# A windowed-attention and routed-experts kernel: new prologue by halves and chunks, new order on every engine

## The chip, the cores and the metric

The kernel runs on one core of a Trainium2 chip. The metric is the device time of one launch in microseconds (us). The engines are TensorE (PE), VectorE (DVE), ScalarE (ACT) and GpSimd (POOL); SyncE (SP) issues all DMAs. Each engine runs its own instructions strictly in order and waits on semaphores, so an instruction that waits holds up everything behind it on its engine. A line such as L653 is a line of the kernel before.

## The reference, cut to what matters

```
x: (8 sequences, 256 tokens, 128);  xn = layernorm(x)
attention (16 heads of 8, window 128):
  g = xn @ Wg.T + bg;  v = xn @ Wv.T + bv
  corr = (g_i . g_j) / (|g_i| |g_j| + 1e-8), masked to the window, (corr + 1) / 2
  fitness = 1 / (denom * sum(1/denom)), denom = mean(corr) + 0.5
  out = (softmax(corr * fitness, masked) @ v) @ Wo.T + bo
experts: scores = softmax(xn @ Wg2), top 4 of 32, capacity 256 per expert
  y = sum over chosen experts of silu(xn @ W1) * (xn @ W3) @ W2 * weight, plus one shared expert
result = x + out + y
```

## The kernel before

There are 16 tiles of 128 tokens; four tiles (two sequences) make a chunk, so there are four chunks. The program has three parts.

The **prologue** takes all 16 tiles through each stage. DVE takes the statistics of all tiles (L681 to L694) and normalises the even tiles (L697); POOL normalises the odd ones (L490). PE turns them (L958), ACT copies them out as `xT` and as a rounded high part `x_hi` (L578, L579), POOL makes the low part `x_lo` (L502). PE projects genes and routing logits (L973) and values (L980). DVE adds the gene bias, squares and sums per head (L707 to L714). DVE then does the routing choice for all tokens (L719 to L743), and only behind it the norms of the genes (L747 to L750), `unit_genes(0)` for the first chunk (L757 to L762) and, behind PE and ACT, `unit_low(0)` (L768). Expert weights are loaded in six pieces through two staging buffers, each rounded by ACT (`split`, L566) and its rest taken by POOL (`piece_rest`, L496).

SP stores the logarithms of the norms (L368), then the first chunk's unit genes (`plane_store`, L374), waits until they have landed, and loads them back as `key_query` (six DMAs, L385); behind these stand the loads of `row_log`, the logarithms spread over all partitions (L405).

The **head** (`run(-1, head)`) starts the first chunk. The **loop** of three turns runs the rest of chunk c together with the start of chunk c+1; `last_turn` runs the rest of the last chunk. One engine's order in head and loop comes from the table `first_time`: each kind of step has a first time and a count, its k-th step is spaced evenly over 16 slots, and all are sorted by time; steps below `SLOTS_AHEAD` belong to the chunk ahead. The times only order one engine's own steps; between engines semaphores decide.

The steps that matter here, for each of 32 heads of a chunk: `score` (PE, two heads at once), `damp` (ACT, two Tanh instructions, L615 and L617), `window` (POOL, two selects, L535 and L537), `correlate` (DVE, L848), `square` (ACT, L641), and by groups `mix_corr` and `mix_square` (PE). For each sequence: `build` (DVE, L839 and L841: values with bias into the buffer that the mix reads, and `key_log`, the bias of Tanh), `plain`, `denominator` and `weigh` (DVE, L880 to L919), `attend` (PE, L1098), `attend_keep` (ACT, L656), `add_attended` (PE) and `add_keep` (DVE). For each of 17 expert pairs: `up1`, `up3` (PE, L1117 to L1119), `silu` (ACT, L653), `glu` (DVE, L869), `gate` (POOL, L546), `high` (ACT, L632), `low` (DVE, L824), `down` (PE). The banks of `up1` and `up3` are single: `up1` of pair k+1 waits for `silu` of pair k, and `silu` of k+1 for `glu` of k.

The routing gates are turned by PE (L1024), kept by ACT (L623), stored by SP (L411) and loaded back as rows (L421).

Of the kernel before, what the change touches and what calls it, by code (L numbers as in the profile page):

```python
# [5 lines left out]
P = 128  # L6


def windowed_attention_and_routed_experts(nc, tokens_in, project_in, bias_in, out_bias_in, attn_out_in,
# [11 lines left out]
    ALU = mybir.AluOpType  # L21
# [15 lines left out]
    QUAD = 4  # L37
# [16 lines left out]
    with ctx:  # L54
# [35 lines left out]
        def cut(high, low, source, bounds):  # L90
            for a, b in zip(bounds, bounds[1:]):
                yield tuple(buf[:, a:b].rearrange("p a b c -> p (a b c)" if len(buf.shape) == 4 else "p a b -> p (a b)")
                            for buf in (high, low, source))

        pieces = [*cut(up_hi, up_lo, up_in, [PAIRS * i // 4 for i in range(5)]),
                  *cut(down_hi, down_lo, down_in, [0, PAIRS // 2, PAIRS])]
        proj_b = sb("proj_b", [P, 2 * D])
# [23 lines left out]
        corr2_first = sb("corr2_0", [P, QUAD, BANDS * P])  # L121
# [25 lines left out]
        turned_log = early(plain[1], 1, 2 * P)[:, 0, :]  # L147
        proj_w = damp[T_RING - 1][:, :, :].rearrange("p a b -> p (a b)")[:, 0:PROJ]
        gene_w = early(plain[0], 1, GL)[:, 0, :]
        gene_b = early(plain[0], 1, D, at=GL)[:, 0, :]  # L150
        stats = early(sums[1], TILES, 6, at=TILES * (HEADS + 8))
# [13 lines left out]
        with ExitStack() as early_ctx:  # L165
            xn, genes, logits = (early_ctx.enter_context(nc.sbuf_tensor(name, [P, TILES, w], f32))
                                 for name, w in (("xn", D), ("genes", D), ("logits", EXPERTS)))
# [4 lines left out]
        corr2 = [corr2_first, sb("corr2_1", [P, QUAD, BANDS * P])]  # L172

        squares = xn
        unit = xn
# [3 lines left out]
        f_flat = row_log[0][:, :, :, :].rearrange("p a b c -> p (a b c)")  # L179
# [7 lines left out]
        fresh_row = f_flat[:, 0:512].rearrange("p (t e) -> p t e", e=EXPERTS)  # L187
# [3 lines left out]
        S = [S0, S1]  # L191

# [10 lines left out]
        SLOTS_AHEAD = 7  # L203
        first_time = {

            "score": (0.95, CHUNK_HEADS // 2),
            "mix_corr": (3.48, GROUPS),
            "mix_square": (3.59, GROUPS),
            "mix_turn": (6.90, OCTETS),
            "up1": (2.24, PAIRS),  # L210
            "up3": (2.60, PAIRS),
            "down": (6.23, PAIRS),
            "plain": (1.38, SEQS),
            "fit": (11.50, SEQS),
            "attend": (12.40, SEQS),
            "add_attended": (12.50, SEQS),
            "finish": (20.99, 1),

            "damp": (0.57, CHUNK_HEADS),
            "square": (2.39, CHUNK_HEADS),  # L220
            "silu": (3.29, PAIRS),
            "high": (5.22, PAIRS),
            "plain_keep": (2.47, SEQS),
            "attend_keep": (12.76, SEQS),
            "y_keep": (21.12, 1),

            "build": (1.11, SEQS),
            "correlate": (2.76, CHUNK_HEADS),
            "mix_keep": (7.54, OCTETS),
            "sum_keep": (8.60, OCTETS),  # L230
            "glu": (4.64, PAIRS),
            "low": (6.62, PAIRS),
            "denominator": (12.75, SEQS),
            "weigh": (13.50, SEQS),
            "add_keep": (13.95, SEQS),
            "finish_keep": (22.44, 1),

            "window": (0.60, CHUNK_HEADS),
            "gate": (3.54, PAIRS),
            "bias": (3.28, 1),  # L240

            "kq_next": (12.00, 1),
            "kq_load": (2.00, 1),
            "log_rows": (-3.67, GROUPS),
            "gate_rows": (0.25, PAIRS),
            "store": (19.78, 1),
# [3 lines left out]
        for kind, (first, count) in first_time.items():  # L250
            spacing = TURN / count * (0.93 if kind in pair_kinds else 1)
            for k in range(count):
                at = first + k * spacing
                if kind == "build" and k == 1:
                    at = 8.94
# [10 lines left out]
            (2.14, ("unit_genes", 0, 1)), (1.40, ("unit_turn", 0, 1)), (1.88, ("unit_high", 0, 1)),  # L266
            (2.85, ("unit_low", 0, 1)), (1.10, ("plane_store", 0, 1)),
            (3.54, ("unit_genes", 1, 1)), (2.80, ("unit_turn", 1, 1)), (3.28, ("unit_high", 1, 1)),
            (4.25, ("unit_low", 1, 1)), (2.20, ("plane_store", 1, 1)),
            (4.94, ("unit_genes", 2, 1)), (4.20, ("unit_turn", 2, 1)), (4.68, ("unit_high", 2, 1)),  # L270
            (5.65, ("unit_low", 2, 1)), (3.60, ("plane_store", 2, 1)),
            (1.21, ("expert_weights", 0, 1)), (2.48, ("expert_gates", 0, 1)),
            (2.68, ("gates_turn", 0, 1)), (3.83, ("gates_keep", 0, 1)), (0.67, ("gates_store", 0, 1)),
# [23 lines left out]
        up_ld = [sem(f"up_ld{i}") for i in range(2)]  # L297
# [23 lines left out]
        gates_stored, logs_stored = sem("gates_stored"), sem("logs_stored")  # L321
# [30 lines left out]
        def _(sp):  # L352
            for c in range(CHUNKS):
                q = slice(c * CHUNK_TILES, (c + 1) * CHUNK_TILES)
                sp.dma_start(x[:, q, :], tokens_in[:, q, :]).then_inc(x_in[c], 16)
# [832 lines left out]
```

## Time and profile before

| | |
|---|---|
| median of 3 runs | 393.48 us (393.12 to 394.43) |
| the profiled execution's own time | 393.49 us |
| its span, first to last instruction | 391.7 us |
| granted TensorE clock, mean | 0.909 |
| busy: PE, DVE, ACT, POOL | 299.9, 280.6, 246.7, 233.1 us |
| shares of the chain that ended last | PE 44%, DVE 22%, issue 11%, DMA 9% |
| DMA | 48.54 MB, 124 GB/s over the span |

The span is the time from the first to the last instruction in the trace; the 1.8 us between it and the execution's own time lie around it. A busy share is an average over prologue, head and loop, which have different limits. "Issue" is time in which the engine on the chain waited for nothing that the profile shows.

### The profile page before, as it was taken

The numbers are of one execution on the slowest core, as the hardware profiler recorded it, in microseconds if no ns is written. First come the engines' busy times: TensorE is split into PE (matmuls) and PEld (weight loads), VectorE is DVE, ScalarE is ACT, GpSimd is POOL, SyncE is SP. The second block draws the span as 40 slices with busy tenths as digits, with TensorE's granted clock in tenths as the row PEclk, the third lists the DMA queues.
The fourth block names the chain that finished last, engine by engine and source line by source line (L and its number), as shares of the span: only waits on it lengthen the run. The fifth ranks groups of instructions, "written<-read, shape, count | busy, mean of one in ns | idle before, by whom it ended". The sixth has DMA issues, their size and how long they took to land.

```text
span 391.7 us, 8441 instructions
## 1 busy us (share of the span) xinstructions
PE 299.9 (77%) x2204; PEld 203.7 (52%) x2204; DVE 280.6 (72%) x536; ACT 246.7 (63%) x574; POOL 233.1 (60%) x369
## 2 busy tenths in 40 slices
PE   0570213667699899879998997789989979998982
PEld 0570003544466576546675674546656746675651
DVE  4499965546459878746698786557987867789583
ACT  1273322654687679476967893858588939875830
POOL 8977221425577478355885792656766918775730
PEclk9997555688699899998999999989999999999996
DMA  6123216248754752823647546434554554645100
GB/s 196 54 61 113 80 68 174 55 136 227 191 147 114 190 125 77 237 73 95 153 109 200 138 88 208 110 92 131 123 165 134 134 161 132 153 114 115 56 0 27
DMA packets 30433, 48.54 MB, mean 124 GB/s; under 512 B 3776, under 2 KB 11200, under 8 KB 30400
## 3 DMA queue, kind: packets, MB, share of 16 engines
q1 hardware_dynamic: 30400, 48.20, 46.2%
q8 instruction: 9, 0.15, 0.2%
q14 instruction: 24, 0.20, 0.2%
HBM read 44.65 MB, written 3.54 MB: 123 GB/s over the span
## 4 chain that ended last, share of the span: by engine, by line
PE 44%; DVE 22%; issue 11%; DMA 9%; POOL 4%; ACT 4%; SPq 3%; DVEq 1%; ACTq 0%; POOLq 0%
PE H L1117 8%; PE U L1061 7%; PE H L1118 5%; PE H L1119 5%; DMA row_log<-logs_dram 4%; PE S L1038 3%; PE Y L1130 3%; DVE xT L869 3%; PE Y L1132 3%; PE Y L1131 3%; DMA up_stage<-gates_dram 2%; DVE xn L713 2%; DMA wo_b<-out_bias_in 2%; DVE corr L848 2%; PE TA L1074 1%
## 5 line engine op out<-in xcount | busy, mean ns | idle before, releaser
L546 POOL TENSOR_TENSOR xT<-xT,up_stage 128x512 f32<-128x512 f32 x64 | 93.1, 1454 | 82.2 <-DVE xT L869 68.4
L848 DVE SCALAR_TENSOR_TENSOR corr<-damp,S 128x384 f32<-128x384 f32 x128 | 66.4, 548 | 40.1 <-PE S L1040 19.2
L535 POOL TENSOR_SCALAR_AFFINE_SELECT damp<-damp 128x256 f32<-128x256 f32 x128 | 61.8, 483 | 44.9 <-ACT damp L617 44.4
L1117 PE MATMUL H<-x_hi,up_hi 128*128 (+1 forms) x136 | 67.1, 494 | 24.5 <-DVE xT L869 12.9
L615 ACT ACTIVATE damp<-row_log,key_log 128x256 f32<-128x256 f32 x128 | 64.1, 501 | 19.5 <-DMA row_log<-logs_dram 15.7
L641 ACT ACTIVATE corr<-corr 128x384 f32<-128x384 f32 x128 | 66.0, 516 | 6.4 <-DVE corr L848 6.0
L824 DVE TENSOR_TENSOR hidden_lo<-xT,hidden_hi 128x512 fp32r<-128x512 f32 x68 | 61.1, 898 | 2.8 <-ACT hidden_hi L632 1.1
L1118 PE MATMUL H<-x_lo,up_hi 128*128 (+1 forms) x136 | 56.4, 415 | 0.0
L869 DVE TENSOR_TENSOR xT<-xT,H 128x512 f32<-128x512 f32 x68 | 46.4, 682 | 13.8 <-ACT xT L653 6.3
L653 ACT ACTIVATE xT<-H 128x512 f32<-128x512 f32 x68 | 40.3, 593 | 25.2 <-DVE xT L869 14.3
L1119 PE MATMUL H<-x_hi,up_lo 128*128 (+1 forms) x136 | 56.2, 413 | 0.0
L1061 PE MATMUL U<-corr,v 128*32 128x256 f32 (+1 forms) x1024 | 51.7, 336 | 0.0
L617 ACT ACTIVATE damp<-row_log,key_log 128x128 f32<-128x128 f32 x128 | 50.2, 392 | 0.0
L1117 PEld LDWEIGHTS H<-x_hi,up_hi 128*128 128x128 f32 x136 | 26.4, 194 | 44.2 <-DVE xT L869 19.5
L537 POOL TENSOR_SCALAR_AFFINE_SELECT damp<-damp 128x128 f32<-128x128 f32 x128 | 46.1, 360 | 0.0
L632 ACT ACTIVATE hidden_hi<-xT 128x512 fp32r<-128x512 f32 x68 | 42.3, 623 | 2.0 <-POOL xT L546 2.0
L1061 PEld LDWEIGHTS U<-corr,v 128*32 128x32 f32 x1024 | 28.2, 111 | 24.4 <-issue 10.3
L1038 PE MATMUL S<-key_query 32*128 32x256 f32 x128 | 26.9, 396 | 16.6 <-DMA key_query<-planes_dram 11.5
L1038 PEld LDWEIGHTS S<-key_query 32*128 32x128 f32 x128 | 12.9, 189 | 37.7 <-issue 18.1
L1119 PEld LDWEIGHTS H<-x_hi,up_lo 128*128 128x128 f32 x136 | 27.3, 200 | 6.5
L656 ACT ACTIVATE outcome<-TB 128x256 f32<-128x256 f32 x8 | 3.1, 384 | 42.0 <-PE TB L1098 42.0
L1130 PE MATMUL Y<-hidden_hi,down_hi 128*128 128x512 f32 x68 | 29.2, 429 | 0.0
(148 smaller groups left out, 456.5 us busy)
## 6 DMA issues: line engine op xcount, KB each, us to landing
row_log<-logs_dram SPq DMA_DIRECT2D x32, 512.0 KB, 5.6
up_stage<-gates_dram SPq DMA_DIRECT2D x128, 128.0 KB, 4.7
key_query<-planes_dram SPq DMA_DIRECT2D x48, 128.0 KB, 3.4
planes_dram<-planes SPq DMA_DIRECT2D x4, 512.0 KB, 4.0
up_stage<-up_in SPq DMA_DIRECT2D x3, 512.0 KB, 7.6
x<-tokens_in SPq DMA_DIRECT2D x4, 256.0 KB, 4.0
tokens_out<-x SPq DMA_DIRECT2D x4, 256.0 KB, 2.4
up_stage<-up_in SPq DMA_DIRECT2D x1, 640.0 KB, 3.8
```

The lines of the kernel that those rows point to most:

```text
L535: nc.gpsimd.affine_select(out=t[:, 0:3:2, :], in_=t[:, 0:3:2, :], compare_op=ALU.is_ge, fill=outside, base=0, pattern=[[0, 2], [1, P]], ch ...
L546: nc.gpsimd.tensor_tensor(hidden[hidden_slot[k]], hidden[hidden_slot[k]], gate_row[slot][:, :], ALU.mult).then_inc(gated_done.sem, 1)
L615: nc.scalar.activation(damp[k % T_RING][:, 0:2, :], rows[:, :, h, :], ACT.Tanh, bias=key_log[s][:, 0, at:at + 1])
L641: nc.scalar.activation(corr2[g % 2][:, h, :], corr[g % 2][:, h, :], ACT.Square, scale=0.5).then_inc(squared2.sem, 1)
L824: nc.vector.tensor_tensor(hidden_lo[slot][:, :], hidden[slot][:, :], hidden_hi[slot][:, :].bitcast(f32), ALU.subtract).then_inc(low_done.s ...
L848: nc.vector.scalar_tensor_tensor(out=corr[g % 2][:, h, :], in0=damp[k % T_RING][:, :, :].rearrange("p a b -> p (a b)"), scalar=1.0, in1=S[ ...
L869: nc.vector.tensor_tensor(hidden[hidden_slot[k]], silu, H3[:, :], ALU.mult).then_inc(glu_done.sem, 1)
L1038: nc.tensor.matmul(S[i][:, 0:SEQ], keys[i][:, 0:P], queries[i], start=True, stop=True)
L1061: last = nc.tensor.matmul(U[h * COL_TILE:(h + 1) * COL_TILE, cols], pair, rhs, start=(power == 0 and t == 0 and side == 0), stop=(t == 1 a ...
L1117: nc.tensor.matmul(bank[:, :], up_hi[:, k, which, :], xs_hi, start=True, stop=False)
L1118: nc.tensor.matmul(bank[:, :], up_hi[:, k, which, :], xs_lo, start=False, stop=False)
L1119: nc.tensor.matmul(bank[:, :], up_lo[:, k, which, :], xs_hi, start=False, stop=True).then_inc(done.sem, 1)
```

## The change: prologue by halves and chunks, a new order in head and loop

- Statistics and normalisation run in two halves of eight tiles. The odd tiles move from POOL to ACT (`odd_rows`, Identity with scale and a `shift` that DVE makes); `x_lo` moves from POOL to DVE and is read from PSUM; the squares of the genes move from DVE to ACT. The turned tokens have four banks in place of two, the genes four in place of two.
- Norms, roots, logarithms and `unit_genes` are split into chunk 0 and the rest. Chunk 0's stand ahead of the routing choice; those of the rest become steps of the head (`rest_norms`, `rest_roots`, `rest_logs`, `rest_turn`, `rest_keep`, `rest_store`).
- The weights come in seven pieces, each into a place of its own, so that no load waits for an earlier piece; pieces 5 and 6 have their rest taken in the head.
- The value bias is folded into the output bias by one matrix product (`bias_turned`), so `build` no longer adds it; `build` moves from DVE to POOL as copies.
- `gates_turn` is PE's first step of the head; the routing's end stands ahead of the first `correlate` on DVE.
- `SLOTS_AHEAD` is 8 in place of 7, and all times of `first_time` are new. The order that follows around `weigh` and `attend_keep` of the first sequence is, on ACT, before: silu 10, damp 23, high 8, square 20, damp 24, **attend_keep**, square 21, silu 11; after: silu 10, plain_keep 1, damp 23, square 20, high 9, silu 11, damp 24, square 21, damp 25, square 22, **attend_keep**, high 10, silu 12. On DVE, before: sum_keep 1, low 7, denominator, correlate 20 and 21, glu 10, **weigh**, low 8, correlate 22; after: low 7, sum_keep 1, correlate 20 and 21, denominator, glu 10, low 8, **weigh**, correlate 22. On PE, before: mix_corr 4, down 6, fit, mix_square 4, up1 11, score 11, up3 11, down 7, **attend**, add_attended; after: down 6, fit, up1 11, mix_corr 4, mix_square 4, score 11, up3 11, down 7, **attend**, up1 12, score 12, add_attended. The second sequence is changed alike.
- ACT's order of the first steps of the head becomes: damp 0, rest_roots, damp 1, damp 2, gates_keep, damp 3, rest_logs, square 0, damp 4, square 1, silu 0. Before: damp 0 to 2, unit_high, damp 3, square 0, plain_keep, damp 4, square 1, damp 5, unit_high, silu 0.

```diff
-        SLOTS_AHEAD = 7
+        SLOTS_AHEAD = 8
...
-            "attend_keep": (12.76, SEQS),
+            "attend_keep": (13.65, SEQS),
...
-            "weigh": (13.50, SEQS),
+            "weigh": (12.76, SEQS),
...
+            def token_load(c):
...
+            token_load(0)
+            token_load(1)
             sp.dma_start(proj_w[:, :], project_in).then_inc(proj_in, 16)
+            sp.dma_start(gene_b0[:, :], bias_in[0:D].partition_broadcast(P)).then_inc(proj_in, 16)
+            token_load(2)
+            token_load(3)
+            for i, (_, _, source, stage) in enumerate(pieces):
+                sp.dma_start(stage, source).then_inc(w_in[i], 16)
...
             sp.wait_ge(logs_kept, 1)
+            logs_store(0, 64, 0, 0)
+            sp.wait_ge(logs_stored[0], 16)
...
+            for i in range(5):
                 piece_rest(i)
...
+                    if kind == "piece_rest":
+                        piece_rest(k)
+                    if kind == "build":
...
+                            nc.gpsimd.tensor_copy(dst, values[:, row, :].rearrange("p o (h s d) -> p (o h) s d", s=2, d=HD))
+                        nc.gpsimd.tensor_copy(key_log[s][:, :, :], half_log[:, rows, :]).then_inc(built.sem, 1)
...
+            root(0)
+            odd_rows(0)
+            keep_tokens(0)
+            root(1)
+            keep_tokens(1)
+            odd_rows(1)
+            keep_high(0)
+            keep_high(1)
+            keep_tokens(2)
+            square_genes(0)
+            keep_tokens(3)
+            keep_high(2)
+            gene_roots(0)
+            square_genes(1)
+            keep_high(3)
+            split(0)
+            gene_logs(0)
+            square_genes(2)
+            square_genes(3)
+            unit_high(0)
+            act.wait_ge(logs_turned, 1)
+            nc.scalar.activation(turned_log[0:64, 0, :], TB[0:64, 0:P], ACT.Copy).then_inc(logs_kept, 1)
             for q in range(CHUNKS):
+                keep_values(q)
+            for i in range(1, 5):
+                split(i)
             act.wait_ge(shifted, 1)
             nc.scalar.activation(prob, shifted_logits, ACT.Exp).then_inc(prob_ready, 1)
+            split(5)
+            split(6)
...
+            norm_rows(0)
+            norm_rows(1)
+            dve.wait_ge(ordered, 5)
+            keep_low(0)
+            keep_genes(0)
+            keep_low(1)
+            keep_genes(1)
+            sum_squares(0)
+            keep_low(2)
+            gene_norms(0)
+            unit_genes(0)
+            keep_genes(2)
+            keep_low(3)
+            keep_genes(3)
+            unit_low(0)
+            for q in range(1, CHUNKS):
+                sum_squares(q)
...
+            nc.vector.tensor_tensor(wo_b[:, :], H1[:, 0:D], wo_b[:, :], ALU.add).then_inc(out_bias, 1)
```

## Rows read from the trace of the kernel before

**Rows 1.** Busy time by stretches: start and end, length, busy by engine, clock, DMA.

```profile
0.00:66.00 66.00, 19.60 (x102) 16.18 (x102) 48.99 (x118) 20.51 (x30) 37.62 (x45) 0.75 0.35 107
...
156.19:232.28 76.09, 68.48 (x526) 46.02 (x526) 56.87 (x104) 55.78 (x137) 48.80 (x82) 0.98 0.54 135
```

**Rows 2.** The chain that ended last, prologue and head: start, length, what.

```profile
52.63 4.00 DMA planes_dram<-planes
...
60.69 5.28 DMA row_log<-logs_dram
...
81.03 2.06 DMA gates_dram<-y_sb
...
90.85 8.79 DMA row_log<-logs_dram
```

**Rows 3.** Timeline of ACT, prologue and head: start, length, instruction, idle before and releaser.

```profile
20.57 1.05 ACT L566 ACTIVATE up_hi<-up_stage 128x1024 fp32r<-128x1024 f32 x1
...
66.00 0.51 ACT L615 ACTIVATE damp<-row_log,key_log 128x256 f32<-128x256 f32 x1 [8.65 <-DMA row_log<-logs_dram]
...
75.47 1.28 ACT L653 ACT_TABLE_LOAD   x1
76.76 0.60 ACT L653 ACTIVATE xT<-H 128x512 f32<-128x512 f32 x1
...
86.26 0.60 ACT L573 ACTIVATE planes<-TA 128x512 fp32r<-128x512 f32 x1 [4.16 <-DMA planes_dram<-planes]
...
99.66 0.51 ACT L615 ACTIVATE damp<-row_log,key_log 128x256 f32<-128x256 f32 x1 [7.09 <-DMA row_log<-logs_dram]
...
103.58 0.58 ACT L653 ACTIVATE xT<-H 128x512 f32<-128x512 f32 x1
```

**Rows 4.** Timeline of DVE, prologue.

```profile
4.45 2.45 DVE L681 BATCH_NORM_STATS2 sums<-x 128x6 f32<-128x128 f32 x12 [4.45 <-DMA x<-tokens_in]
...
8.41 1.17 DVE L684 BATCH_NORM_AGGREGATE moments<-sums 128x2 f32<-128x6 f32 x16
...
11.20 2.14 DVE L697 TENSOR_SCALAR xn<-x,moments,rstd 128x128 f32<-128x128 f32 x8
...
33.23 1.57 DVE L719 MAX8 sums<-logits 128x8 f32<-128x32 f32 x16
...
35.56 2.74 DVE L723 TENSOR_TENSOR per_tile<-sums 128x16 f32<-128x16 f32 x1
...
38.23 0.41 DVE L726 TENSOR_SCALAR corr<-corr 128x512 f32<-128x512 f32 x1
...
43.45 0.43 DVE L743 TENSOR_TENSOR corr<-corr 128x512 bf16<-128x512 bf16 x1
...
51.84 0.69 DVE L768 TENSOR_TENSOR planes<-TA,planes 128x512 fp32r<-128x512 f32 x1 [1.84 <-ACT planes L573]
...
59.30 1.21 DVE L783 TENSOR_TENSOR_SCAN corr<-sums,Y 128x512 f32<-128x512 f32 x1
...
62.32 1.03 DVE L793 TENSOR_TENSOR outcome<-corr 128x512 f32<-128x512 f32 x1
```

**Rows 5.** Timeline of POOL, prologue.

```profile
10.58 0.47 POOL L485 COPY plain<-damp 128x64 f32<-128x64 f32 x2 [1.25 <-DMA wo_b<-out_bias_in]
...
11.60 6.64 POOL L490 TENSOR_SCALAR xn<-x,moments,rstd 128x128 f32<-128x128 f32 x8
...
35.00 3.27 POOL L496 TENSOR_TENSOR up_lo<-up_stage,up_hi 128x1280 fp32r<-128x1280 f32 x1 [1.28 <-ACT up_hi L566]
```

**Rows 6.** Timeline of PE: a turn in the prologue, an attend in the loop.

```profile
50.06 1.12 PE L998 MATMUL TA<-ident,xn 128*128 128x128 f32 x4 [3.82 <-DVE xn L762]
...
207.85 0.44 PE L1098 MATMUL TB<-ident,outcome 128*128 128x128 f32 x2 [1.06 <-DVE outcome L919]
```

**Rows 7.** From the page's costliest groups: busy, mean ns of one, idle before, releaser.

```profile
L656 ACT ACTIVATE outcome<-TB 128x256 f32<-128x256 f32 x8 | 3.1, 384 | 42.0 <-PE TB L1098 42.0
```

**Rows 8.** Timeline of ACT in the loop.

```profile
243.71 0.38 ACT L656 ACTIVATE outcome<-TB 128x256 f32<-128x256 f32 x1 [5.73 <-PE TB L1098]
```

More of the change, by code:

```diff
@@ L86, in windowed_attention_and_routed_experts @@
         down_lo = sb("down_lo", [P, PAIRS, D], f32r)
[L90 to L97, printed above, removed]
+        gene_b0 = sb("gene_b0", [P, D])
+        value_b = sb("value_b", [P, 1])
         wo = sb("wo", [P, D])
@@ new lines, in windowed_attention_and_routed_experts @@
+            "score": (0.31, CHUNK_HEADS // 2),
+            "mix_corr": (3.27, GROUPS),
+            "mix_square": (3.27, GROUPS),
+            "mix_turn": (6.26, OCTETS),
+            "up1": (1.56, PAIRS),
+            "up3": (2.03, PAIRS),
+            "down": (5.57, PAIRS),
+            "plain": (2.19, SEQS),
+            "fit": (11.07, SEQS),
+            "attend": (12.06, SEQS),
+            "add_attended": (12.42, SEQS),
+            "finish": (21.66, 1),
+            "damp": (1.09, CHUNK_HEADS),
@@ new lines, in windowed_attention_and_routed_experts @@
+            "square": (2.63, CHUNK_HEADS),
+            "silu": (3.43, PAIRS),
+            "high": (5.08, PAIRS),
+            "plain_keep": (4.45, SEQS),
+            "attend_keep": (13.65, SEQS),
+            "y_keep": (21.80, 1),
+            "build": (2.37, SEQS),
+            "correlate": (1.92, CHUNK_HEADS),
+            "mix_keep": (6.77, OCTETS),
+            "sum_keep": (7.81, OCTETS),
+            "glu": (3.57, PAIRS),
+            "low": (5.54, PAIRS),
+            "denominator": (12.31, SEQS),
@@ L265, in windowed_attention_and_routed_experts @@
         head_only = [
[L266 to L273, printed above, removed]
+            (0.00, ("expert_weights", 0, 1)),
+            (0.07, ("gates_turn", 0, 1)),
+            (0.10, ("expert_gates", 0, 1)),
+            (0.13, ("piece_rest", 5, 1)),
+            (0.55, ("gates_store", 0, 1)),
+            (0.72, ("rest_norms", 0, 1)),
+            (1.17, ("piece_rest", 6, 1)),
+            (1.25, ("rest_roots", 0, 1)),
+            (1.84, ("rest_turn", 0, 1)),
+            (2.22, ("gates_keep", 0, 1)),
+            (2.48, ("rest_store", 0, 1)),
+            (2.62, ("rest_logs", 0, 1)),
+            (3.18, ("unit_turn", 0, 1)),
+            (3.33, ("unit_turn", 1, 1)),
+            (3.43, ("plane_store", 0, 1)),
+            (3.50, ("unit_genes", 0, 1)),
+            (4.18, ("unit_genes", 1, 1)),
+            (4.25, ("rest_keep", 0, 1)),
+            (4.75, ("unit_low", 0, 1)),
+            (4.93, ("unit_high", 0, 1)),
+            (5.28, ("unit_high", 1, 1)),
+            (5.43, ("unit_turn", 2, 1)),
+            (6.07, ("unit_low", 1, 1)),
+            (6.32, ("unit_genes", 2, 1)),
+            (6.98, ("unit_low", 2, 1)),
+            (7.10, ("plane_store", 2, 1)),
+            (7.25, ("unit_high", 2, 1)),
+            (7.99, ("plane_store", 1, 1)),
         ]
@@ L591, in _ @@
-            act.wait_ge(logged, 1)
-            nc.scalar.activation(half_log[:, :, :], norm[:, :, :], ACT.Copy, scale=0.5).then_inc(half_ready, 1)
-            split(CHUNKS)
-            act.wait_ge(logs_turned, 1)
-            nc.scalar.activation(turned_log[:, :], TB[:, 0:2 * P], ACT.Copy).then_inc(logs_kept, 1)
-            unit_high(0)
-            for i in range(CHUNKS + 1, len(pieces)):
-                split(i)
+            split(5)
+            split(6)
             for count in (damped, squared2, silu_done, high_done, y_kept):
@@ L812, in run @@
                         unit_low(k + 1)
+                    if kind == "rest_norms":
+                        gene_norms(1)
                     if kind == "expert_weights":
```

452 lines of the change are left out of this document (246 added, 206 removed).

## The prediction

> **What bounds the kernel now.** I read the busy time by stretches first, then the chain of waits, then each engine's timeline in the prologue, and last ACT's waits in the loop. Up to 66.0 us no head of attention has started, and PE is busy 19.6 of 66 us; a turn of the loop takes 76.09 us with PE busy 68.5 [rows 1]. So the two parts have different limits. The prologue is a chain through DVE, which is busy 49 of the 66 us, with two things in line at its end: the routing choice (33.23 to 43.88) stands ahead of the first chunk's unit genes, and behind these stand the plane store and the row load [rows 1, 2, 4]. The loop is PE with some 7.6 us of holes a turn. The reader is to see there that ACT stands idle 42.0 us before eight `attend_keep` instructions, 5.25 us each, two a chunk [rows 7, 8]: ACT waits there for DVE's `weigh` and PE's `attend`, and the next `silu` stands behind it, on which `up1` waits.
>
> I count by four marks on ACT: first Tanh at 66.0, first `silu` at 76.76, sixth `silu` at 103.58, and the turns behind [rows 1, 3].
>
> **A. To the first Tanh.** Three lines of work meet there; each is walked from rows.
>
> DMA line. Eight tiles of statistics take two thirds of 2.45 us, 1.6; from the first aggregation to the first normalised tile it is 2.8 us for 16 tiles (8.41 to 11.20), so some 2.4 for eight; four even tiles are half of 2.14, 1.1 [rows 4]. From 4.45 a half takes 5.1, so the two halves end at 14.7. The odd tiles took POOL 6.64, which goes [rows 5]. On ACT a tile of 128 columns is not shown; the nearest rows are 1.05 for 1024 columns with no column operand and 0.51 for 256 with one [rows 3], which bound it by 0.13 and 0.51. I take 0.3: four run beside DVE's four, nearly hidden; at 0.51 a half is 1 us longer. Behind this DVE does some twelve things of the size of the subtraction of 0.69 (three low parts, two chunks of genes, sums, norms, three steps of `unit_genes`): 8.3 us, so unit genes stand at 23. PE turns them in 1.1 [rows 6]. ACT's `unit_high` stands behind the squares of the last genes, which need four more such steps of DVE (2.8, to 25.8); with two ACT copies of 0.6 and the low part 0.69 the planes are whole at 27.8. SP is in order: the logarithms' store ahead must land (I take the 2.06 of the gates' store), to 29.5; the plane store lands in 4.00; six key loads are issued in 4.06 (56.63 to 60.69); the row load lands in 5.28 [rows 2]. Sum: 29.5 + 4.0 + 4.1 + 5.3 = 42.9.
>
> DVE and PE line. Three sums (2.1) after 27.8, then the routing choice, 10.65 in the trace, to 40.5. In it one instruction on 16 columns took 2.74, up to 38.30, when POOL's piece of 3.27 from 35.00 ended at 38.27 [rows 4, 5]: DVE can be held by a POOL instruction to its end. In the new order two long pieces and the two of the head can fall here, so 38 with no block and 46 with three. Weights, bias and counting add 1.9, the gates 4.05 (59.30 to 63.35), then on PE the gates' turn and the first scores 2: score at 48.4, with ends 46 and 54.
>
> POOL line. `build` now stands behind pieces 5 and 6. Their split waits for Exp, whose input is ready 5.4 us into the routing (33.23 to 38.64) [rows 4], so at 35.2; Exp and one split (0.6 and 1.25) give 37, two pieces of 3.27 give 43.6. `build` on POOL is not in the trace. Its lower bound is copies at 0.235 per 64 columns [rows 5], 1.0 in all; its upper bound is 3.3, if it goes at the 0.83 per 128 columns of POOL's normalisation. I take 1.3, as a copy is nearest to the copies. So Tanh can begin at 45 by POOL, 43 by DMA, and what it feeds by PE at 48.4. I take 47: **A is −19**, between −23 (DMA alone) and −13 (all blocks).
>
> **B. First Tanh to first silu**, 10.8 us before. Between them ACT now has rest_roots and rest_logs among the Tanh steps. A table load is 1.28 [rows 3]; Sqrt, Tanh, Ln, Tanh, Silu are five where one stood: 6.4. Five heads of Tanh at 0.51 and half as much for the second, smaller instruction [rows 3] are 3.8, the other six instructions at about 0.5 are 3.1, and one wait for DVE's rest_norms about 1: 14.3. **B is +3.5**, between +1 (two loads fall into waits) and +8 (the scores come at 54 and hold the first square). The Trainium skill, page "ScalarE: Activation LUTs", section "What ACT_TABLE_LOAD costs", gives each switch a drain of about 1.38 us besides the load. By the trace the load begins at 75.47 and `silu` at 76.76, so there is none in that place; with it five loads would cost 6.9 us more.
>
> **C. First to sixth silu**, 26.8 us before. In it ACT waited 4.16 for a plane store and 7.09 for a row load [rows 3], which took 8.79 beside the gates' rows [rows 2]. Now `gates_keep` is ACT's fifth step, so the row load leaves some 5 us later (four issues, landing 2.06) and lands 10 to 14 us after `gates_keep`, beside about 15 us of ACT work. The first wait moves too, since chunk 0's planes have long been stored. Against this SP now holds at `rest_store` until ACT's rest_keep, with a row load and a plane store behind it, and ACT has four new copies. **C is −4**, between −11 (both waits gone) and +3.
>
> **Hand-offs.** The walk has some thirty steps between engines, counted at nothing; at 0.1 us each they are **+3**.
>
> **D. The loop.** `attend_keep` stands one `silu`, two Tanh heads and two squares later: 0.6 + 1.4 + 1.0, so ACT's wait should fall from 5.25 to about 2. What that is worth is read on PE, which waited 1.06 at attend and then for the late `silu` [rows 6]. No more than 7.6 us a turn can be won, since PE is busy 68.5 [rows 1]. I take 1.5 a turn, as PE's own wait at attend is nearest, for the three and a half turns in which the order differs: **D is −5**, between −27 (all of the 7.6) and the +22 of the slower rival below. Moving `build` takes 512 columns a turn, 0.7 us or more, from DVE, which is not the bound (57 of 76), and adds 2.6 to POOL (49 of 76), 6.6 at its upper bound: nothing, under cover of PE; were POOL at its limit it would cost just that.
>
> The tail behind the last pairs keeps its sequence: nothing. Sum: −19 + 3.5 − 4 + 3 − 5 = −21.5, on the profiled execution's 393.49, which is the median (393.48): **372**.
>
> **Rivals.** *The routing line rules the head.* Should three POOL pieces hold DVE in the routing, score begins at 54 and the pieces themselves are late; A is −13, C is 0, D is 0: 393.5 − 13 + 3.5 + 3 = 387; half of this case is 383. For it: the blocked instruction in the trace. Against it: most of the routing's instructions ran at their size beside POOL's piece. *The loop gains all it can.* If ACT's waits were what opens PE's holes, a turn falls to about 71: three turns and a half of 5.5 in place of 1.5, another −14: 358. Against it: part of the holes are at the turn's end. *Slower: PE is held at attend.* On DVE two `correlate` now stand ahead of `denominator` and one `low` ahead of `weigh`, 1.1 and 0.7 later, and the PE queue behind attend holds `up1` and `score`, without which ACT and DVE have no work. If the hold grows from 1.06 to 3.8 us at each of eight attends, it takes 22 us: 372 + 5 + 22 = 399. It decides from 3.1 us a hold on, 16.5 in all, which is what A to C bring. Against it: PE has a group of the mix more to do in front. *The drain of the skill's page* would make B +10.4, 379; the trace speaks against it. *It does not do what it says:* the prologue's gain could be waited away at rest_store and the gates, so that the sixth `silu` comes no sooner: 393.
>
> **How the numbers follow.** Forecast 0.55 (its own range 364 to 380), routing line 0.17 (380 to 390), loop wins all 0.15 (352 to 364), drain 0.03, slower 0.07 (393 to 405), nothing 0.03. The range of 8 in 10 runs from 359 to 388. A change of 0.3%, 1.2 us, is about what can be told from none: faster 0.90, same 0.03, slower 0.07.
>
> **What would show it.** First Tanh near 47, first `silu` near 62, the sixth near 86; nine table loads or so in all, none with a gap before the next instruction; no long wait of ACT for a row load in the head; `attend_keep` waiting about 2 us, and turns of 75. A first Tanh behind 53, or a turn above 78, makes the prediction wrong; so does a PE that waits over 3 us at each attend.

## The result and the profile after

The kernel after takes 346.19 us (343.92 to 347.31), before on the same chip 393.71 (393.12 to 394.43): a ratio of 0.8785, 95% interval 0.8732 to 0.8838. The forecast was 372 with a range from 359 to 388, so the gain is 47.5 us (21.5 were forecast), and the time lies below the range. The profiled execution took 345.19 us.

The page of after: busy time by engine, the DMA engines in 40 slices, and the shares of the chain that ended last.

```profile
PE 282.1 (82%) x2207; PEld 202.2 (59%) x2207; DVE 280.8 (82%) x524; ACT 257.1 (75%) x596; POOL 228.9 (67%) x383
...
DMA  6901008358564757644773566177845435645000
...
PE 62%; DVE 16%; issue 7%; ACT 6%; DMA 5%; SPq 1%; PEld 1%; POOL 0%; DVEq 0%; ACTq 0%; PEldq 0%; POOLq 0%
```

After by stretches, as [rows 1]: to the first Tanh, from there to the sixth `silu`, and a whole turn.

```profile
0.00:59.09 59.09, 19.72 (x97) 15.57 (x97) 46.45 (x121) 24.16 (x43) 27.79 (x38) 0.76 0.37 117
59.09:90.90 31.81, 21.79 (x142) 14.74 (x143) 21.06 (x36) 29.45 (x64) 16.36 (x34) 0.77 0.65 167
...
137.05:201.99 64.94, 63.42 (x526) 45.46 (x525) 57.20 (x99) 55.57 (x137) 50.54 (x88) 1.00 0.56 158
```

The marks on ACT, in us (the first two of before are [rows 3], the turns begin at the first `silu` of a chunk):

| | before | after | change | forecast |
|---|---|---|---|---|
| A, to the first Tanh | 66.00 | 59.09 | −6.9 | −19 |
| B, to the first `silu` | 10.76 | 12.78 | +2.0 | +3.5 |
| C, to the sixth `silu` | 26.82 | 19.03 | −7.8 | −4 |
| from there to chunk 1 | 52.61 | 46.15 | −6.5 | |
| turn of chunk 1 | 76.09 | 64.94 | −11.2 | |
| turn of chunk 2 | 77.27 | 65.04 | −12.2 | |
| chunk 3 and the tail | 82.1 | 76.4 | −5.8 | |

The last four are D: −35.6, forecast −5. So A, the prologue, gave less than half of its forecast, and D, the loop, seven times as much.

What held the prologue is on SP's queue. Its timeline in after [rows 2 for before]:

```profile
31.66 0.41 SPq L419 DMA_DIRECT2D planes_dram<-planes  x1
49.41 3.99 SPq L430 DMA_DIRECT2D key_query<-planes_dram  x6
53.44 1.10 SPq L456 DMA_DIRECT2D row_log<-logs_dram  x2
```

and SP's waits (total, times, longest):

```profile
SPq L424 <- PEq L1143: 17.3, 1, 17.3
```

L424 is the first line of `kq_load`: it waits for `scored`, and L1143 is the line in which PE gives that counter its first increment. Such increments, given once ahead of an engine's head and loop, tell the others that the buffers are free at the start. That line stands behind PE's wait for the routing choice (`chosen_ready`). From 31.66 on SP stood 17.3 us for it, with no transfer under way from 34.1.

ACT in after, answering to [rows 3], and one `attend_keep` of the loop, answering to [rows 8]:

```profile
59.09 0.51 ACT L709 ACTIVATE damp<-row_log,key_log 128x256 f32<-128x256 f32 x1 [17.76 <-DMA row_log<-logs_dram]
...
59.91 1.28 ACT L654 ACT_TABLE_LOAD   x1
61.20 0.36 ACT L654 ACTIVATE num<-num 128x192 f32<-128x192 f32 x1
...
70.58 1.28 ACT L757 ACT_TABLE_LOAD   x1
71.87 0.60 ACT L757 ACTIVATE xT<-H 128x512 f32<-128x512 f32 x1
...
181.39 0.37 ACT L760 ACTIVATE outcome<-TB 128x256 f32<-128x256 f32 x1
```

Each load ends where the next instruction begins. The last row has no wait; of eight `attend_keep` only the last one waits, 7.09 us.

DVE in after, the normalisation's start and the routing choice, answering to [rows 4]:

```profile
6.94 3.24 DVE L793 TENSOR_SCALAR var_eps<-moments 128x8 f32<-128x8 f32 x1
...
40.40 2.78 DVE L902 TENSOR_TENSOR corr<-corr,per_tile 128x512 bf16<-128x512 bf16 x1
43.22 2.98 DVE L903 TENSOR_TENSOR corr<-corr 128x512 bf16<-128x512 bf16 x1
46.23 2.98 DVE L904 TENSOR_TENSOR corr<-corr 128x512 bf16<-128x512 bf16 x1
```

and POOL's pieces beside it, answering to [rows 5]:

```profile
40.30 2.34 POOL L544 TENSOR_TENSOR down_lo<-planes,down_hi 128x1024 fp32r<-128x1024 f32 x1
42.60 6.34 POOL L544 TENSOR_TENSOR up_lo<-up_stage,up_hi 128x1280 fp32r<-128x1280 f32 x2
```

The subtraction of 512 bf16 columns took 0.43 in [rows 4] and takes 2.98 here; each of the three ends 0.3 to 0.5 us behind the end of a POOL piece (42.6, some 45.8 as the middle of two, 48.9). The first row, on eight columns, takes 3.24 beside POOL's memsets.

### The profile page after: what moved, and what is told of

Read it like the earlier page. It is cut to its first block, busy times and chain, and to the rows that moved or that the text cites. A ratio compares the mean times of both kernels' runs of the same rounds, so it can differ in the third digit from the quotient of the medians.

```text
span 343.4 us, 8510 instructions
## 1 busy us (share of the span) xinstructions
PE 282.1 (82%) x2207; PEld 202.2 (59%) x2207; DVE 280.8 (82%) x524; ACT 257.1 (75%) x596; POOL 228.9 (67%) x383
## 3 DMA queue, kind: packets, MB, share of 16 engines
q1 hardware_dynamic: 30704, 48.14, 49.2%
## 4 chain that ended last, share of the span: by engine, by line
PE 62%; DVE 16%; issue 7%; ACT 6%; DMA 5%; SPq 1%; PEld 1%; POOL 0%; DVEq 0%; ACTq 0%; PEldq 0%; POOLq 0%
PE H L1262 10%; PE U L1202 10%; PE H L1264 8%; PE H L1263 8%; PE S L1179 5%; PE Y L1276 5%; PE Y L1277 4%; PE Y L1278 4%; PE TA L1215 2%; DMA planes_dram<-planes 2%; DVE num L1022 2%; PE TB L1245 2%; DMA row_log<-logs_dram 2%; DVE num L1028 2%; DVE num L1025 1%
## 5 line engine op out<-in xcount | busy, mean ns | idle before, releaser
L600 POOL TENSOR_TENSOR xT<-xT,up_stage 128x512 f32<-128x512 f32 x64 | 90.6, 1416 | 27.6 <-DVE xT L988 20.3
L589 POOL TENSOR_SCALAR_AFFINE_SELECT damp<-damp 128x256 f32<-128x256 f32 x128 | 63.5, 496 | 49.6 <-ACT damp L711 49.5
L958 DVE TENSOR_TENSOR hidden_lo<-xT,hidden_hi 128x512 fp32r<-128x512 f32 x68 | 66.9, 984 | 1.0 <-ACT hidden_hi L736 0.9
L1262 PE MATMUL H<-x_hi,up_hi 128*128 (+1 forms) x136 | 62.3, 458 | 1.5 <-ACT xT L757 1.4
L1264 PE MATMUL H<-x_hi,up_lo 128*128 (+1 forms) x136 | 54.4, 400 | 0.0
L1263 PE MATMUL H<-x_lo,up_hi 128*128 (+1 forms) x136 | 54.1, 398 | 0.0
L1202 PE MATMUL U<-corr,v 128*32 128x256 f32 (+1 forms) x1024 | 48.2, 329 | 0.0
L591 POOL TENSOR_SCALAR_AFFINE_SELECT damp<-damp 128x128 f32<-128x128 f32 x128 | 45.2, 353 | 0.0
L1264 PEld LDWEIGHTS H<-x_hi,up_lo 128*128 128x128 f32 x136 | 25.9, 191 | 6.1
L1263 PEld LDWEIGHTS H<-x_lo,up_hi 128*128 128x128 f32 x136 | 26.1, 192 | 2.4
```

The source lines that it names most:

```text
L589: nc.gpsimd.affine_select(out=t[:, 0:3:2, :], in_=t[:, 0:3:2, :], compare_op=ALU.is_ge, fill=outside, base=0, pattern=[[0, 2], [1, P]], ch ...
L600: nc.gpsimd.tensor_tensor(hidden[hidden_slot[k]], hidden[hidden_slot[k]], gate_row[slot][:, :], ALU.mult).then_inc(gated_done.sem, 1)
L958: nc.vector.tensor_tensor(hidden_lo[slot][:, :], hidden[slot][:, :], hidden_hi[slot][:, :].bitcast(f32), ALU.subtract).then_inc(low_done.s ...
L1202: last = nc.tensor.matmul(U[h * COL_TILE:(h + 1) * COL_TILE, cols], pair, rhs, start=(power == 0 and t == 0 and side == 0), stop=(t == 1 a ...
L1262: nc.tensor.matmul(bank[:, :], up_hi[:, k, which, :], xs_hi, start=True, stop=False)
L1263: nc.tensor.matmul(bank[:, :], up_hi[:, k, which, :], xs_lo, start=False, stop=False)
```

## Experiments: the prologue

Theory: two things that the prediction left out or underpriced hold the prologue, PE's first increments and the POOL pieces in the choice. Rival: the choice itself is the line that ends last, so neither alone brings anything.

**PE's first increments ahead of the choice**, in after:

```
             project_values(3)
+            for count in (scored, mix_done, mix_turned, ...):
+                pe.sem_inc(count.sem, count.per)
             pe.wait_ge(genes_kept, TILES // 2)
...
             pe.wait_ge(logs_kept, 1)
-            for count in (scored, mix_done, mix_turned, ...):
-                pe.sem_inc(count.sem, count.per)
```

> The changed kernel with PE's first increments of its counters moved ahead of its wait for the routing choice. Theory 3 (SP's first key load, which waits for PE's score counter, stood from the landing of the plane store, some 36 us, to 49.4 us for that increment alone): the key loads start at 36 instead of 49.4, the first row load lands near 45; then build on POOL (50.5) and DVE's own increment (49) hold the first Tanh: 51 to 52 instead of 59.1, and the time falls by 4 to 8 us, 338 to 342. Rival (the plane store itself landed only at 49.3, held by traffic): nothing changes, 346.

338.17 us, 0.8606 of before [0.8554, 0.8658], 8.0 less than after. The first Tanh, on ACT:

```profile
48.71 0.51 ACT L709 ACTIVATE damp<-row_log,key_log 128x256 f32<-128x256 f32 x1 [10.28 <-DVEq L935]
```

10.4 us sooner, and what it waits for now is DVE's own first increments (L935), which stand behind DVE's choice. So the hidden wait is shown, and the next of its kind behind it.

**Pieces behind the choice**, in after:

```
-            (0.13, ("piece_rest", 5, 1)),
+            (2.40, ("piece_rest", 4, 1)),
+            (2.45, ("piece_rest", 5, 1)),
...
-            (1.17, ("piece_rest", 6, 1)),
+            (2.50, ("piece_rest", 6, 1)),
...
-            for i in range(5):
+            for i in range(4):
...
                     if kind == "build":
+                        pool.wait_ge(chosen_ready, 1)
```

> The changed kernel with POOL's weight pieces 4, 5 and 6 put behind the routing choice (POOL waits for it) and behind the first build. Theory 4 (DVE's last four routing instructions took 10.2 us because each was held by a POOL piece; 1.7 us without): the choice ends near 41 instead of 49.2, everything behind it 6 to 8 us sooner, first Tanh near 52, time 338 to 341. Rival (these instructions are slow of themselves, or what waits for the pieces gives the gain back): within 2 us of 346.

339.09 us, 0.8608 [0.854, 0.8676], 7.1 less than after. The same three instructions of DVE:

```profile
40.75 0.69 DVE L904 TENSOR_TENSOR corr<-corr,per_tile 128x512 bf16<-128x512 bf16 x1
41.48 0.42 DVE L905 TENSOR_TENSOR corr<-corr 128x512 bf16<-128x512 bf16 x1
41.94 0.42 DVE L906 TENSOR_TENSOR corr<-corr 128x512 bf16<-128x512 bf16 x1
```

Without a POOL piece beside them they take 1.5 us in place of 8.7: POOL held DVE. SP's wait still stood at the choice's end, and that came sooner.

**The memset later**, in after:

```
+            pool.wait_ge(xn_even, TILES // 2)
             nc.gpsimd.memset(key_query[1][:, :, :, :].bitcast(f32), 0.0).then_inc(cleared, 1)
```

> The changed kernel with POOL's clearing of the second key buffer and of the value buffers put behind the last even token tile. Theory 5 (in the first half one DVE instruction on 8 columns took 3.24 us, as it was held by POOL's memset; 0.17 without): all of the prologue up to the choice comes 3 us sooner, 342 to 344 us. Rival (the 3 us are waited away behind it): 346.

342.77 us, 0.8712 [0.8657, 0.8766], 3.4 less than after, though the two intervals overlap; the row of 3.24 takes 0.17, and the plane store is issued at 28.58, 3.1 sooner.

**All three, with DVE's first increments ahead of its choice as well**, in after the three edits above and

```
+            for count in (mix_kept, sums_kept, correlated, ...):
+                dve.sem_inc(count.sem, count.per)
             for t in range(TILES):
                 last = nc.vector.max(top8[:, t, :], logits[:, t, :])
...
-            for count in (mix_kept, sums_kept, correlated, ...):
-                dve.sem_inc(count.sem, count.per)
```

> The changed kernel with PE's and DVE's first counter increments ahead of the routing choice, POOL's pieces 4 to 6 behind it, and the memsets late: the edits of the three runs before together, and DVE's increments. If they take away different waits, first Tanh comes near 43 (row load; 59.1 before), first silu near 56, and the time is 328 to 334. If they take away the same wait from two sides (each alone gave 7 to 8 us), it is 336 to 339.

331.73 us, 0.8417 [0.8358, 0.8476]: 14.5 less than after, and the fastest of this study. First Tanh at 44.07, first `silu` at 61.17. The memset's own gain is not in it: the plane store is issued at 31.67 as in after. On DVE:

```profile
22.05 3.94 DVE L854 SCALAR_TENSOR_TENSOR genes<-genes,planes 128x512 f32<-128x512 f32 x1
...
48.70 3.59 DVE L936 TENSOR_TENSOR outcome<-corr 128x512 f32<-128x512 f32 x1
```

0.69 and 1.02 us elsewhere: POOL's work was moved, and it holds DVE in another place.

**The last two pieces later still**, on top of that:

```
-            (2.45, ("piece_rest", 5, 1)),   (2.50, ("piece_rest", 6, 1)),
+            (4.50, ("piece_rest", 5, 1)),   (5.45, ("piece_rest", 6, 1)),
```

> The variant with early credits, late pieces and late memset (331.7 us), with the last two pieces moved on from 2.45 and 2.50 to 4.50 and 5.45 in POOL's head. There the gates' multiplication on DVE took 3.59 us between POOL's pieces and ACT waited 4.21 us for the gates' turn. If POOL's pieces hold DVE, that row falls to about 0.5 us and the first silu comes 2 to 4 us earlier: 328 to 330 us. Rival: the gates' chain is late for another reason, within 1 us of 331.7.

333.98 us, 0.8492 [0.842, 0.8564], not told apart from the run before it. The row of 3.59 fell to 1.03 and the first `silu` came at 55.14, 6.0 sooner; but ACT then waited 4.8 us for a row load, and the sixth `silu` came at 79.33 against 80.41. That row load was held by the edit itself. SP's `gates_store` ends with a wait for all pieces, and the row load stands behind it on SP:

```profile
SPq L452 <- POOL up_lo L546: 9.3, 1, 9.3
```

The last piece, moved to 57.21, ended at 60.13, and the load was issued at 60.20. DVE's stand of 3.7 us, which the profile leaves without a releaser, ended as the `silu` behind ACT's wait did (67.64).

## Experiments: the loop

**The attend chain.** Theory: ACT's wait at `attend_keep` is the loop's lever. Rival: it is one of several waits in a turn. In before:

```
-            "attend_keep": (12.76, SEQS),   "add_attended": (12.50, SEQS),
+            "attend_keep": (13.45, SEQS),   "add_attended": (12.97, SEQS),
```

> The kernel before with two keys moved: attend_keep from 12.76 to 13.45, so that it stands behind the next silu on ACT, and add_attended from 12.50 to 12.97, behind the next up1 and score on PE. Prologue and all else as before. Theory 1 (ACT's wait of 5.25 us at each of eight attend_keep is what a turn loses, nearly one for one): some 10 us a turn, in all 30 to 40 us less, 355 to 365 us; the wait before attend_keep falls below 1.5 us each. Theory 2 (the turn gains by the many other moves on DVE, PE and POOL, or by the boundary at slot 8): less than 10 us, 384 or more. Theory of the prediction (1.5 us a turn): 388.

406.31 us, 1.037 [1.0276, 1.0465]: slower by 11.2, though ACT's waits of [rows 7] fell from 42.0 to 2.4. DVE's `add_keep` now waits 17.8 us for PE in place of 7.3, and the next `glu` stands behind it. So the chain behind it was moved too, in before with the two keys above:

```
-            "add_keep": (13.95, SEQS),  "finish": (20.99, 1),
+            "add_keep": (14.90, SEQS),  "finish": (21.70, 1),
-            "finish_keep": (22.44, 1),  "store": (19.78, 1),
+            "finish_keep": (22.97, 1),  "store": (21.00, 1),
```

> The kernel before with the whole chain behind weigh moved later, not attend_keep alone: attend_keep 13.45, add_attended 12.97, add_keep 14.90, finish 21.70, finish_keep 22.97, store 21.00. Theory 6 (attend, attend_keep, add_attended and add_keep are one chain through four engines; moved alone, attend_keep passes its wait on to add_keep, which stands ahead of the next glu on DVE; moved together, nothing waits): the ACT wait is gone and the time falls to 355 to 380. Theory 2 (the turn's gain comes from elsewhere): 390 to 406.

395.76 us, 1.0065 [1.0021, 1.011]. No gain. And the other way round, in after, `attend_keep` from 13.65 to 12.70, then `add_keep` from 14.60 to 13.14:

> The changed kernel with attend_keep alone put back one pair, from 13.65 to 12.70, between silu 10 and silu 11 as it stood before; add_attended stays late. Theory 1: ACT waits 4.5 to 5.8 us at each attend_keep again and the time rises by 30 to 40 us, to 375 to 388. Theory 2: under 10 us more, 356 at most.

> The changed kernel with add_keep alone put back from 14.60 to 13.14, ahead of the next glu on DVE, as it stood before. Theory 6: DVE waits there for add_attended, glu and silu behind it are late, and the time rises by 10 to 25 us, to 356 to 371. Theory 1 (only ACT's place counts): within 3 us of 346.

364.83 (0.9308 [0.9227, 0.9388]) and 357.75 us (0.9059 [0.8943, 0.9175]): 18.6 and 11.6 us lost. So the chain's place is worth nothing in before and up to 19 us in after.

What else stood in before's turn is in PE's own waits (156.19 to 232.28):

```profile
PE H L1117 <- DVE xT L869: 5.1, 5, 2.1
```

and in the run with the whole chain late (154.18 to 232.88), first PE's:

```profile
PE H L1117 <- DVE xT L869: 8.8, 4, 6.3
```

then DVE's in the same stretch:

```profile
DVE xT L869 <- issue: 5.9, 1, 5.9
```

DVE's `glu` (L869), which frees `H` for PE, is late because DVE stands there with no releaser. It stands where its loop starts anew. In before, DVE's branch at the loop's end (L943) and what follows it, where the stand comes in two parts:

```profile
L943 DVEq COMPARE_BRANCH  x3: 55/63/63, 172.4 to 325.8; - x3
```

```profile
175.66 0.69 DVE L869 TENSOR_TENSOR xT<-xT,H 128x512 f32<-128x512 f32 x1 [2.17 <-issue]
...
180.09 1.02 DVE L848 SCALAR_TENSOR_TENSOR corr<-damp,S 128x384 f32<-128x384 f32 x2 [2.54 <-issue]
```

One packet of the instruction queue lies in each part (172.3 to 175.6, 176.9 to 180.0). That queue moves 6 packets in this turn and 5 in the next, from 232.28 to 309.55:

```profile
q14 instruction: 5, 0.04, 0.2%
```

In after it moves 2 in the turn from 137.05, and none in that from 201.99 to 267.03; DVE has no such stand in either. The Trainium skill, page "Runtime: NRT & Kernel Launch", section "Instruction fetch mechanics", says that a taken branch to a target outside the instructions held forces a fetch before execution goes on. The traces agree in what they show: a stand behind the branch, with a packet in it.

**The move of `build`.** Theory: it made DVE's loop body fit. Back on DVE in after (0.60, 7.30), and alone on POOL in before (0.45, 8.40, with its bias add), then with the chain late as above:

```
-                        dve.wait_ge(tb_written["plain"].sem, ...)
+                        pool.wait_ge(tb_written["plain"].sem, ...)
...
-                            nc.vector.tensor_tensor(dst, values[...], bias, ALU.add)
+                            nc.gpsimd.tensor_tensor(dst, values[...], bias, ALU.add)
```

> After, with the build steps put back on DVE (keys 0.60 and 7.30; the biases stay folded, so they are plain copies). Theory of the back edge: the loop body of before's DVE is refilled at each back edge (two issue waits of 2.2 to 2.5 us a turn, 24 packets on the instruction queue against 14 after), and moving build off DVE made the body shorter; then the packets go back to about 24, DVE's issue waits of 4 to 6 us a turn come back, and the kernel takes 358 to 364 us. Rival, as the prediction had it, that the move of build is worth nothing: 344 to 349 us and no issue waits at the back edge.

> Before, with the build steps alone moved to POOL (keys 0.45 and 8.40, ahead of the windows that need them; the bias add goes along). Theory of the back edge: DVE's two issue waits at the back edge vanish, the instruction queue carries about 14 packets, and the three back edges give 12 to 16 us: 377 to 383 us. Rival 1, nothing: 392 to 396. Rival 2, the wait vanishes but ACT's wait at attend_keep (10.4 us a turn) takes all of it, since that stands in the same turn: issue waits gone and 390 to 395.

> Before, with both: build on POOL as in the run above, and the attend chain moved later (attend_keep 13.45, add_attended 12.97, add_keep 14.90, finish 21.70, finish_keep 22.97, store 21.00), which alone gave nothing (395.76 against 395.3). If the chain's move needs the back edge cleared first, the turns fall from 77 to 66 to 70 us and the kernel to 360 to 370 us. Rival: the two are independent, so this takes what the build run takes (within 3 us), and the rest of the loop's gain lies in the other orders (windows, glu, low, gate).

350.19 us (0.8866 [0.8801, 0.8931]), 388.42 (0.9864 [0.9774, 0.9954]) and 390.02 (383.37 once and three times 389.65 to 390.71, without an interval). In before DVE's stand vanishes with `build`, and so do the packets (1 and none in the two turns); 5.6 us are won, the theory's 12 to 16 are not. Back in after, the median is 4.0 us higher, not clear of noise, as the intervals overlap, and the stand does not come back, so the presence of `build` is not what decides. A turn of DVE's trace, with waits and register steps, has 287 instructions in before and 289 in this run, so length is not either. Where the body lies is a guess that was not tried. Chain and `build` together, with turns of 74.9 in the profiled execution, are not told apart from `build` alone.

**The loop as a whole.** Before's prologue with all of after's loop keys, eight steps ahead, and `build` on POOL; in before, with the move of `build` above and every key of the loop as in the change:

```
-        SLOTS_AHEAD = 7
+        SLOTS_AHEAD = 8
...
-            "score": (0.95, CHUNK_HEADS // 2),
+            "score": (0.31, CHUNK_HEADS // 2),
...
```

> Before's prologue, with after's orders in the loop: every key of the loop's steps as after has it, eight steps ahead, build on POOL with its bias add; the head's own steps keep their places against the steps of their engine. If the loop's part of the gain (35.6 us by the marks) is its own, the turns take 64 to 67 us and the kernel 355 to 363 us. Rival, that it hangs on the new prologue or the folded biases: turns above 70 us, 370 to 390.

352.28 us, 0.897 [0.8924, 0.9016]: 41.3 of the 47.5 us, with before's prologue. Its turn:

```profile
144.07:209.50 65.43, 63.94 (x526) 45.45 (x525) 56.95 (x99) 55.60 (x137) 50.96 (x88) 1.00 0.67 157
```

**Orders in the middle of a turn**, taken back in after as far behind their engine's first step as before has them, all three sets, then the first, then the second:

```
-            "mix_corr": (3.27, GROUPS),  "mix_square": (3.27, GROUPS),
+            "mix_corr": (2.84, GROUPS),  "mix_square": (2.95, GROUPS),
-            "square": (2.63, CHUNK_HEADS),  "silu": (3.43, PAIRS),  "high": (5.08, PAIRS),
+            "square": (2.91, CHUNK_HEADS),  "silu": (3.81, PAIRS),  "high": (5.74, PAIRS),
-            "glu": (3.57, PAIRS),  "low": (5.54, PAIRS),
+            "glu": (3.80, PAIRS),  "low": (5.78, PAIRS),
```

> After, with three sets of keys put back as far from their engine's first step as before has them: PE's mix_corr 2.84 and mix_square 2.95, ACT's square 2.91, silu 3.81 and high 5.74, DVE's glu 3.80 and low 5.78; the attend chain and build stay. If what is left of the loop's gain (about 25 us beside build and the chain's first row) lies in these orders, 361 to 376 us. Rival, that the attend chain carries it and these are slack: 344 to 351.

> After, with PE's mix_corr at 2.84 and mix_square at 2.95 alone (they then stand ahead of the score that they stood behind). If PE in before waited for the correlation and its squares with ready matmuls queued behind, this costs 8 to 20 us (354 to 366). Rival, ACT's order or DVE's is what counts: 344 to 349.

> After, with ACT's square at 2.91, silu at 3.81 and high at 5.74 alone: each one stands behind another Tanh or two, as in before. If ACT's order sets when the squares and the silus come, 8 to 20 us (354 to 366). Rival, ACT has slack (75% busy): 344 to 349.

369.51 us (0.9418 [0.9334, 0.9502]), 361.03 (0.9229 [0.9157, 0.9302]) and 353.37 (0.8996 [0.8924, 0.9067]): 23.3, 14.8 and 7.2 us lost. Then put into before: PE's mix alone (3.91, 3.91), and the whole of it, chain and middle (mix 3.91, `square` 2.11, `silu` 2.91, `high` 4.56, `glu` 4.41, `low` 6.38), without the move of `build`:

> Before, with PE's mix_corr and mix_square alone moved to 3.91, as far behind score as after has them; taken back from after they cost 15 us. If each order brings its gain by itself, 376 to 384 us. If the orders work only together (the next wait in the turn takes the place of the one that goes), within 5 us of before: 389 to 398.

> Before, with the attend chain late as in the run that gave nothing, and with it PE's mix (3.91, 3.91), ACT's square, silu and high (2.11, 2.91, 4.56) and DVE's glu and low (4.41, 6.38); build stays on DVE. If these orders together are the loop's gain, turns of 66 to 70 us and 358 to 372 us, 5 to 10 above the run with all of after's loop, since DVE's back edge still waits. Rival, that something else in after's loop (build, SP's order, the place of plain_keep) is needed too: turns above 73, over 378.

401.27 us (1.0171 [1.0106, 1.0237]) and 391.74 (0.9943 [0.9905, 0.9981]). All these orders without the move of `build` bring 2.4 us, and not in the turns: these take 78.74 and 78.59 us, longer than before's 76.09 and 77.27. In the first of them, by stretches (clock is the third number from the end):

```profile
168.00:175.20 7.20, 2.40 (x39) 1.34 (x37) 0.62 (x2) 0.95 (x3) 0.65 (x2) 0.88 0.71 176
175.20:182.00 6.80, 6.06 (x21) 4.69 (x22) 5.13 (x10) 5.14 (x12) 4.50 (x7) 0.63 0.03 10
182.00:189.00 7.00, 7.00 (x61) 4.92 (x59) 6.73 (x11) 5.61 (x13) 4.56 (x9) 1.00 0.52 91
...
203.00:231.91 28.91, 26.16 (x195) 18.51 (x194) 22.54 (x41) 20.04 (x50) 17.66 (x30) 0.88 0.50 121
```

and on DVE, then on PE, the rows that end the first of these:

```profile
175.20 0.69 DVE L869 TENSOR_TENSOR xT<-xT,H 128x512 f32<-128x512 f32 x1 [6.58 <-issue]
```

```profile
175.94 0.79 PE L1117 MATMUL H<-x_hi,up_hi 128*128 x1 [5.54 <-DVE xT L869]
```

From 168 to 175 every compute engine is idle for most of the time, behind DVE; then PE runs at a granted clock of 0.63, partly at the lower of its two levels. Two neighbours there, and the same two at a clock of 1.00:

```profile
179.09 0.63 PE L1118 MATMUL H<-x_lo,up_hi 128*128 x1
179.52 0.63 PE L1119 MATMUL H<-x_hi,up_lo 128*128 x1
...
187.50 0.39 PE L1118 MATMUL H<-x_lo,up_hi 128*128 x1
187.73 0.40 PE L1119 MATMUL H<-x_hi,up_lo 128*128 x1
```

They start 0.43 us apart in place of 0.23. Nine matmuls run so here, so by an estimate from these rows (nine times 0.20) the stand of 6.6 us costs 1.8 more than itself. From this run to the one with the whole loop 39.5 us are won. They differ by `build`, but also by the places of `plain`, `plain_keep`, `denominator` and `weigh`, by SP's order, the finish and the step ahead, which were not tried one by one, so what carries the 39.5 is open.

## Why the prediction was wrong

**A, forecast −19, came to −6.9. The DMA line lacked a wait.** Its terms were near: plane store issued at 31.66 (29.5 forecast; a store of 2.06 behind 27.8 would have given 29.9, and with the memset later it was 28.58), key loads 3.99 (4.06), row load to 59.09, 5.65 behind its issue (5.28). Between the store's landing at about 34 and the key loads at 49.41 stand 15.3 us that the sum had at nothing. The walk followed SP's order, but not PE's, on whose counter SP's step waits. In before SP shows no wait for PE there, since the choice stood ahead of the unit genes; the new order uncovered it. Moving the increments gave 10.4 us and brought the mark to 48.71, near the forecast 47. At 59.09 it lay behind 53, which the prediction had named as a sign of being wrong.

**A, second: "38 with no block and 46 with three".** It was the upper end and beyond: the choice ended at 49.2. The pieces behind the choice take 7.1 us off the kernel. The rival *the routing line rules the head* had this at a chance of 0.17, without the increments that tie the DMA line to it. What spoke against it, that most of the choice's instructions "ran at their size beside POOL's piece", was a misreading of before: that piece ended at 38.27, most of the choice ran behind it, and POOL's next piece began at 46.33. The same trace has three more holds like it, in DVE's gene squares (L713). The last of them:

```profile
29.71 2.34 POOL L496 TENSOR_TENSOR up_lo<-up_stage,up_hi 128x1024 fp32r<-128x1024 f32 x1
...
46.33 2.66 POOL L496 TENSOR_TENSOR down_lo<-up_stage,down_hi 128x1024 fp32r<-128x1024 f32 x1 [8.06 <-ACT down_hi L566]
```

```profile
30.29 2.30 DVE L713 TENSOR_TENSOR xn<-genes 128x512 f32<-128x512 f32 x1
```

The first of the four squares took 0.90.

**B, +3.5, came to +2.0.** The mechanism was right: five loads of 1.28 between the marks, eight in all, none with a gap. None stood between Exp, whose load began at 37.08, and the first Tanh. The Trainium skill's page "ScalarE: Activation LUTs", section "Table sets: the hidden batching unit", lists the two in one set; the trace agrees. The rival with a drain is out.

**C, −4, came to −7.8**, inside its bounds: ACT is busy 16.85 of the 19.03 us between first and sixth `silu`, where it waited 4.16 and 7.09 before [rows 3].

**Hand-offs, +3**: not told apart from the rest.

**D, forecast −5, came to −35.6. This is the step that failed most, in three sentences.** *"No more than 7.6 us a turn can be won, since PE is busy 68.5"*: a turn fell by 11.15, because busy time is no floor. The same 526 matmuls are busy 63.42 us in after. In before a part of the turn ran at a lower clock behind DVE's stand (0.66 from 176 to 181); with eight matmuls 0.20 us further apart there, as in the rows shown above for another run, this is by an estimate 1.6 of the 5.1 us. What makes up the rest is not shown. *"I take 1.5 a turn, as PE's own wait at attend is nearest"*: the nearest row was the wrong one. PE's largest wait in before's turn was the 5.1 us for DVE's `glu` shown above, which the prediction does not have; the wait of [rows 7] was ACT's: its removal alone cost 11.2 us, and with the chain behind it moved too it gave nothing. *"Moving `build` ...: nothing, under cover of PE"*: it takes DVE's stand away, 5.6 us by itself, and without it the orders gave 2.4. The rival *the loop gains all it can* had the sign and half of the size (5.5 a turn, 19 in all), by the same false floor. The misses of A and D have opposite signs: the total is 26 us off, D alone 31.

**Slower: PE held at attend.** It waits there 6.7 us in seven times, 2.6 at most; in before it was 6.6 in five, 2.6 at most [rows 6 for one]: no such hold.

**The places of the gain.** By the run with before's prologue the loop's orders and `build` carry 41.3 us, and the new prologue the remaining 6; in the fastest run, with the increments and pieces moved, it is 20 (352.28 to 331.73). One by one the loop's parts give −5.6 (`build`), +0.5 (chain), +7.1 (mix) and −2.4 (chain and middle); taken out one by one they cost 4.0 (`build`, not clear of noise), 18.6 and 11.6 (the chain's two places), 14.8 (mix) and 7.2 us (squares). These don't add. The reading that fits them is that several waits stand in each turn, and the one that is left takes what the others give; the run with `add_keep` waiting in place of `attend_keep` shows one such case, the others are argued.

## What to carry to other kernels

Ask of each semaphore that a moved step waits on where its first increment is given, in that engine's own order: an increment ahead of a loop is a wait on all that stands in front of it. Price a loop's new order from the waits of the engine that bounds it, as a whole; one wait alone tells neither what its removal gives nor what its return costs. Take no floor from the busy time of an engine whose clock or waits change with the order.

## What the runs showed of the hardware

DVE stood 2.2 to 6.8 us at a time behind the branch of its loop with packets of the instruction queue beside it, in each variant with before's prologue and `build` on DVE, and turn by turn in no other. In a stand of 6.6 us the other engines were idle for most of it, and in the three turns that were looked at stretch by stretch PE came back at a granted clock of 0.60 to 0.66. A POOL subtraction held DVE's bf16 subtraction of 0.42 us for 2.98. A DVE instruction on eight columns took 3.24 us beside POOL's memsets and 0.17 without.
